# A GRU with attention on one Trainium2 core: gate products of the first half with 32 columns, and the projection split over two steps

### What is the reference?

```python
def cell(h, x):                                   # 256 times, one after the other
    gi, gh = x @ W_ih + b_ih, h @ W_hh + b_hh
    i_r, i_z, i_n = jnp.split(gi, 3, axis=-1)
    h_r, h_z, h_n = jnp.split(gh, 3, axis=-1)
    r, z = jax.nn.sigmoid(i_r + h_r), jax.nn.sigmoid(i_z + h_z)
    n = jnp.tanh(i_n + r * h_n)
    return (1.0 - z) * n + z * h

q, k, v = hs @ Wq, hs @ Wk, hs @ Wv               # rope on q and k; 16 heads, two halves each
attn = rms_norm(causal_attn(q1, k1, v) - lam * causal_attn(q2, k2, v), ln_w, ln_b)
x = x + (attn * (1.0 - LAMBDA_INIT)).reshape(b, s, D) @ Wo
x = x + ffn(cond2(x, cond_2048))                  # top-1 of 8 experts, bitlinear weights and inputs
```

### Which lines change?

The first half's R and Z products are written with 32 moving columns in place of 64 (the second half's have 32 already). The 36 projection products of an iteration are issued as 18 at step 0 and 18 at step 1; the waits stand ahead of the first 18, and the signal behind the last.

```diff
-            def project(v):
-
-                pe.wait_ge(hist_rdy, v(1))
-                past(pe, rot_rdy, v(-8))
-                for m in range(6):
+            def project(v, ms):
+
+                if ms[0] == 0:
+                    pe.wait_ge(hist_rdy, v(1))
+                    past(pe, rot_rdy, v(-8))
+                for m in ms:
                     for k in range(KC):
                         for wp in range(3):
                             last = mm(bP[:, m * 2 * COLS:(m + 1) * 2 * COLS], wqp[:, k, wp, m * P:(m + 1) * P],
                                       hist[:, :, k * B:(k + 1) * B, :].rearrange("p u b c -> p u (b c)"),
                                       start=(k == 0 and wp == 0), stop=(k == KC - 1 and wp == 2),
                                       skip_group_check=True)
-                last.then_inc(proj_mm, U)
+                if ms[-1] == 5:
+                    last.then_inc(proj_mm, U)
...
-                        step(v, s, 32 if L == T else 64, side_by_side(s, L, Lp))
+                        step(v, s, 32, side_by_side(s, L, Lp))
...
                     if s == 0 and L:
-                        project(v)
+                        project(v, range(3))
+                    if s == 1 and L:
+                        project(v, range(3, 6))
```

### Where does the old version spend its time?

How to read it: one execution, slowest core, us unless ns; L and a number is a source line. 1 busy time by engine, 2 the same in 40 slices (tenths; PEclk the granted TensorE clock), 3 DMA queues, 4 the chain that set the end, 5 groups by cost and what they waited for, 6 DMA issues and landing times.

```text
span 876.1 us, 38036 instructions
## 1 busy us (share of the span) xinstructions
PE 788.2 (90%) x12926; PEld 691.0 (79%) x12926; DVE 686.1 (78%) x3700; ACT 462.8 (53%) x1792; POOL 277.0 (32%) x692
## 2 busy tenths in 40 slices
PE   4387999999999999999999999999999999546986
PEld 2156899999999999999888888888888888335444
DVE  3856788888888887888888888888888886846695
ACT  2544466666656665665555666666555555404421
POOL 2330333333333333333333333333333333003440
PEclk9788999999999999999999999999999999675799
DMA  7100000000000000000000000000000000000000
GB/s 244 27 1 2 3 13 12 12 12 23 13 12 12 12 12 12 12 12 13 3 15 12 12 12 12 12 12 12 2 1 0 0 0 1 1 0 1 1 18 31
DMA packets 13185, 13.54 MB, mean 15 GB/s; under 512 B 2300, under 2 KB 12376, under 8 KB 13144
## 3 DMA queue, kind: packets, MB, share of 16 engines
q1 hardware_dynamic: 13144, 13.01, 4.7%
HBM read 11.96 MB, written 1.05 MB: 15 GB/s over the span
## 4 chain that ended last, share of the span: by engine, by line
PE 60%; DVE 23%; ACT 7%; issue 6%; DMA 1%; SPq 1%; DVEq 1%; POOL 0%; ACTq 0%; POOLq 0%
PE bank_R L1266 10%; PE bank_A L1315 6%; PE bank_Z L1248 6%; PE bank_M L1302 4%; PE bank_P L1289 4%; PE bank_O L1327 4%; PE bank_S L1302 4%; PE bank_N L1276 4%; PE bank_R L1248 3%; PE bank_A L1318 2%; DVE nsum L860 2%; DVE hp L860 2%; DVE d0h L876 2%; ACT d0n L593 2%; PE bank_O L1326 2%
## 5 line engine op out<-in xcount | busy, mean ns | idle before, releaser
L500 POOL TENSOR_TENSOR qb<-qT,cf 128x128 f32<-128x128 f32 x256 | 119.4, 473 | 142.8 <-DVE hp L888 107.4
L1315 PE MATMUL bank_A<-Cm,pr 128*128 128x64 f32 x768 | 128.3, 276 | 0.3 <-ACT As L614 0.3
L1266 PE MATMUL bank_R<-hp,whp 128*128 128x64 f16 x2192 | 120.0, 203 | 5.5 <-DVE hp L860 5.0
L1315 PEld LDWEIGHTS bank_A<-Cm,pr 128*128 128x128 f32 x768 | 105.8, 191 | 17.8 <-DVE Cm L927 2.4
L1248 PE MATMUL bank_Z<-hp,whp 128*128 128x64 f16 (+1 forms) x2048 | 112.0, 201 | 0.0
L614 ACT COPY As<-bank_A 128x192 f32<-128x192 f32 (+1 forms) x256 | 87.4, 342 | 37.5 <-PE bank_A L1318 37.1
L1266 PEld LDWEIGHTS bank_R<-hp,whp 128*128 128x128 f16 x2192 | 96.4, 98 | 13.3 <-DVE hp L860 7.4
L1327 PE MATMUL bank_O<-As 128*128 128x64 f32 x512 | 92.4, 262 | 0.4 <-DVE om L932 0.2
L1276 PE MATMUL bank_N<-hp,whp 128*128 128x16 f16 x2048 | 91.6, 174 | 0.0
L860 DVE TENSOR_TENSOR_SCAN nsum<-d0n,bank_N 128x48 f32<-128x48 f32 x256 | 64.6, 252 | 30.6 <-ACT d0n L593 29.5
L1248 PEld LDWEIGHTS bank_Z<-hp,whp 128*128 128x128 f16 x2048 | 87.0, 101 | 0.0
(11 more groups left out here) (348 smaller groups left out, 2188.3 us busy)
## 6 DMA issues: line engine op xcount, KB each, us to landing
ar_att<-in_L_ffn_wg SPq DMA_DIRECT2D x8, 256.0 KB, 2.7
ar_att<-in_L_ffn_wu SPq DMA_DIRECT2D x8, 256.0 KB, 2.6
ar_att<-in_L_ffn_wd SPq DMA_DIRECT2D x8, 256.0 KB, 2.5
xtb<-in_x SPq DMA_DIRECT2D x4, 256.0 KB, 5.2
out<-ar_v SPq DMA_DIRECT2D x32, 32.0 KB, 1.8
ar_whh<-in_L_cond_W_hh SPq DMA_DIRECT2D x1, 768.0 KB, 4.4
ar_wih<-in_L_cond_W_ih SPq DMA_DIRECT2D x1, 768.0 KB, 6.7
cf<-in_consts SPq DMA_DIRECT2D x1, 571.0 KB, 5.2
```

The source lines that it names most:

```text
L500: g.tensor_tensor(qb[:, n % 4], qT[:, h, :, b].unsqueeze(1).broadcast_to([P, SM, U]), C["qmask"].unsqueeze(2).broadcast_to([P, SM, U]), AL ...
L1266: last = mm(copies(bR, wide // B)[:, :, o:o + B], w(0, m, k, wp), h[:, k, :, part].unsqueeze(1).broadcast_to([P, wide // B, B]), start=Fal ...
L1315: mm(bA[:, c * 64:(c + 1) * 64], pr[:, n % 2, c * P:(c + 1) * P], Cm[:, n % 2], start=True, stop=True)
```

### How long did it take before?

| what | value |
|---|---|
| time, median of 3 | 880.72 us |
| the profiled execution: time, span | 878.14 us, 876.1 us |
| TensorE busy, whole span | 788.2 us (90%) |
| VectorE, ScalarE busy, whole span | 686.1 us (78%), 462.8 us (53%) |
| 300 to 400 us (first half): TensorE, VectorE busy, granted clock | 99.01 us, 81.45 us, 1.00 |
| 600 to 700 us (second half): the same | 98.44 us, 83.59 us, 1.00 |
| 78 to 80 us (end of iteration 0): TensorE busy, granted clock | 1.45 us, 0.50 |
| starts of two steps' R products there | 76.78 us and 79.66 us |
| starts of R products from 300 us | 300.17, 302.40, 304.98, 308.25, 310.49, 313.03, 315.28, 318.06, 320.73 us |
| the 36 projection products at 306.25 us: start of the first to start of the score | 1.05 us |

### Faster or slower?

The kernel now needs 3.1% less time.

| | before | after |
|---|---|---|
| time, median | 880.87 us (880.04 to 886.33, 4 runs) | 853.61 us (851.30 to 855.99, 4 runs) |
| ratio, 95% interval | | 0.9688 [0.9659, 0.9716] |
| profiled execution: time, span | 878.14, 876.1 us | 853.61, 851.6 us |
| 200 to 300 us: TensorE, weight loads, VectorE busy | 98.77, 95.46, 81.30 us | 94.82, 90.96, 88.92 us |
| 80 to 100 us: granted clock | 0.92 | 0.51 |

What follows compares the result with a forecast made beforehand. The prediction took TensorE's own work and the recurrence, close together, to bound the first half. From 880.87 us, 23 us for the columns and perhaps 1 us for the split led to 857 us, range 847 to 873.

Steps and rivals of the forecast that it cites:

- Two limits, and both must shrink: First half: TensorE's own work (2.23 us a step) and the recurrence (2.25 us) lie close; the change shrinks both.
- 23 us for the columns, 0.17 us a step: First half, R and Z with 32 columns: 0.17 us saved in each of 136 steps, 23 us.
- the upper level of iteration 1 with 64 columns: Granted clock 1.00 from 88 to 90 us; so 2.4 GHz should hold later, except perhaps in iterations 0 and 1.
- 1 us for the split, nothing in the second half: Projection in two parts: hides some wait inside R, perhaps 1 us in the first half; second half nothing, TensorE full.
- R gives only 0.10 us to the recurrence: First half: R's second eight products wait for h's remainder, about 0.35 us after the first can start; about 0.10 us saved.
- the recurrence's 0.23 us: First half, each step: what thin R and Z products together take off the recurrence, R about 0.10 of 0.23 us.
- The kernel slower through the clock: Clock at 1.2 GHz in a quarter of the first half: 34 times 0.63 us lost, 17 won, 885 us; slower 0.12.

### Why the total was right, and what was wrong in its terms

The kernel went from 880.87 to 853.61 us; 857 us (847 to 873) had been forecast. The main cause: the R and Z products of the first half took 0.38 us less of TensorE in each step, and in the first half both TensorE's own work and the recurrence had stood at about 2.25 us a step. Taken on top of the split these 32-column products were worth 22.5 us (876.13 to 853.61). The other part is the split, and it is larger than forecast. An iteration below is eight steps of the recurrence; the first half is iterations 0 to 16, a full iteration one from 2 on, and step 6 is a plain step, without projection.

1. **Two limits, and both must shrink: right.** With thirteen idle products of 0.37 us put into each step behind the gate products, the whole gain was gone (879.86 us): TensorE's work is a limit. With 64 columns kept and 0.21 us a step of attention work left out instead (part of the attention is then not computed), step 6 stayed at 2.33 us with R starting 0.06 us behind the scan that gives h; with the thin products it went to 2.10: the recurrence is one as well.

2. **23 us for the columns, 0.17 us a step: near in size, but without a price for the clock.** With the 32-column products alone a full iteration of the first half went from 20.55 to 19.17 us, which is 0.17 us a step, but the kernel took 865.02 us, a gain of 15.7. Most of the difference is the clock. Iteration 0 took 40.9 us in place of 36.7, iteration 1 gained 0.4 us in place of 1.4, and in iterations 7 and 14 the granted clock fell to the lower level for some microseconds, which made them 1.7 and 0.9 us longer than their neighbours. With the split already in, the columns brought 22.5 us: 0.20 us a step in the full iterations (20.45 to 18.8 us), less what the clock cost at the start. Keeping 64 columns in iterations 0 and 1 of the changed kernel took iteration 0 from 40.4 to 36.6 us and the median from 853.61 to 850.59. Iteration 1 went from 18.3 to 16.9 us when idle products held the clock at 1.00. The forecast had named iterations 0 and 1 as the place where the clock might fall, and had put no price on it. It took the upper level of iteration 1 with 64 columns as a sign for later steps; in the profiled execution without the split that failed twice, and with the split it held. What decided this isn't shown.

   The Trainium skill, "TensorE: Matmul & The Clock Gate", section "HAM oscillation — how this bites in real kernels", advises for thin products between waits to keep TensorE fed without breaks or to pad them. This case agrees: the padded products, whose 64 columns repeat 4 (R) or 8 (Z) different ones, kept 0.92 of the full clock from 80 to 100 us, the thin ones 0.51, and idle products beside the thin ones kept 1.00 in iteration 1.

3. **1 us for the split, nothing in the second half: the step that failed.** Without the split the changed kernel takes 865.02 us and with it 853.61: it is worth 11.4 us, 7.6 in iterations 2 to 16 and 4.2 in 17 to 31 by the traces. With 64 columns it is worth 4.6 us (1.8 to 5.5 by its interval). Even that is more than 1 us. Two things were misread.
   - In the first half the thin products leave TensorE room in each step, but not for 1.05 us of projection at once. Put together, the 36 products made the next R start 0.85 us behind the end of the scan; split, 0.29 us, and step 0 (the one with the projection) then takes 2.10 us, as a plain step does. Steps 0 and 1 together went from 4.89 to 4.52 us, which is 5.5 us in fifteen iterations. The rest of the 7.6 us is of the size of what the two falls of the clock cost without the split (2.6 us).
   - In the second half TensorE was held to be full, as it showed 98.44 us busy in 100. It isn't: a plain step's work took 2.23 us from one R to the next (494.65 to 496.88 us), and the steps were 2.68 us apart on average (21.43 us for eight). Eight times 2.23 us and 1.05 us for the projection make 18.9 us, so by this estimate about 2 us of each iteration were free, little other work being left. Step 1, to which half of the projection went, was 2.85 us before and after (iterations 18 to 26): there VectorE is last. Step 0 went from 2.61 to 2.40 us.

   VectorE and ScalarE in that step 1 of the kernel before:

```profile
496.84 0.42 DVE L900 TENSOR_REDUCE qkv<-bank_P 128x128 f32<-128x256 f32 x1
...
497.44 0.42 DVE L914 TENSOR_REDUCE nmx<-bank_M 128x1 f32<-128x256 f32 x1
497.78 0.21 DVE L927 TENSOR_TENSOR Cm<-selL,rl 128x64 f32<-128x64 f32 x1
497.91 0.20 DVE L860 TENSOR_TENSOR_SCAN rsum<-d0z,bank_R 128x24 f32<-128x24 f32 x1
...
498.14 0.22 ACT L593 ACTIVATE d0n<-rsum 128x8 f32<-128x8 f32 x1 [0.65 <-DVE rsum L860]
```

   R's last product was issued before 497.08 us, yet the scan that sums R starts at 497.91, behind the reduction of the projection, a maximum and Cm. A step that VectorE holds has room for more products.

   The Trainium skill, "Perfetto Trace Analysis", section "Identifying the Most-Contended Engine", says that the busy share of matmuls is no good measure of how close TensorE is to its limit, as they are pipelined, and names the weight loads' share as a better one. The rows agree: before the change matmuls 98.77 and 98.44 us in 100 (200 to 300 us, and 600 to 700), weight loads 95.46 and 88.59, and with wide products the second half had the more room (3.5 us of the split's gain, the first about 1).

4. **R gives only 0.10 us to the recurrence, because its second eight products wait for the rounding remainder of h: wrong.** After the change R starts at 297.66 us and the remainder has ended at 297.44, since TensorE comes late to the step; R's full 0.24 us count. With only R thin the kernel took 857.23 us, and a full iteration had 1.43 of the 1.63 us that R and Z bring together. Z, forecast as the larger share of the recurrence's 0.23 us, brought 0.20 us in eight steps on top of R; Z alone wasn't tried.

5. **The kernel slower through the clock: named, and not what happened.** The clock was 1.00 from 120 us to the end of the first half. Its fall in the first 105 us cost 3.0 us by the medians of the kernels with and without 64 columns in iterations 0 and 1, and some 5 (3.8 in iteration 0, 1.3 in iteration 1) against thin products at the upper clock, an estimate from three traces.

So that the total came within 4 us was partly luck. Counted with the columns first, their term was 7 us too large and the split's 10 us too small. Counted with the split first, the columns' 22.5 us hide a larger gain a step and a loss by the clock that had no price, and the split's 4.6 us stand against 1. The two parts help each other, and a sum of separate terms has no place for that.

### What carries over to other kernels?

Before a stretch of work is moved or called free, find for each step which engine ends it, by the distances of one marker from step to step; an engine that shows 98% busy can still have about a tenth of its time free. Work that can wait is cheapest in pieces of the size of the room in each step, or in a step that another engine holds. When filler columns are taken out, look at the granted clock first where little else runs. There filler paid: on the recurrence (64 columns) it saved 3.8 us in iteration 0; in iteration 1 filler behind the gate products gave 16.9 us, and wide gate products 18.1 at the same clock. So filler belongs off the recurrence. Idle products in iteration 0 weren't tried.

### What did the runs show of the hardware?

- Products with 64 moving columns were not all spaced alike. R and Z, whose 64 columns repeat 4 and 8 different ones (not 8 and 16, as the section on the kernel has it) and go to sixteen and eight separate places in the bank, took 41 ns each (0.65 us for 16), while the projection's 64 took 29 ns (1.05 us for 36) and the idle products 28 ns (0.37 us for 13). With 32 columns R and Z took 25 ns. The Trainium skill, "TensorE: Matmul & The Clock Gate", section "Back-to-back issue gap", gives about 25 ns for anything up to 64 columns; by that the change would have saved nearly nothing on TensorE. It agrees with the 32-column products and nearly with the projection (29 ns), not with the 41 ns, and the measurement decides. The access pattern is the difference that the code shows, but no run changed it alone, and which side of it would cost the time, input or output, wasn't tried.
- Iteration 1, which waits for the recurrence, felt the clock by 1.3 us: with thin products it lasted 18.3 us at 0.55 of the full clock, and 16.9 us at 1.00 with idle products beside them. With wide ones at 1.00 it lasted 18.6 us, so thin and slow came out like wide and fast.
- A fall of the clock in a full iteration did not last: in iterations 7 and 14 of the kernel with thin products but no split it was at 1.00 again within 9 us, in the first with TensorE busy all of the 6 us before, and cost 1.7 and 0.9 us.
